# Four message-passing layers on a graph: first and last edge stage with eight slots for rows and sums, written out

## What was changed

The first and last edge stage get eight slots for rows and for sums. POOL issues the scatter of group t-7 (first stage) or t-8 (last stage) with the gather of group t; in the last four or five groups it issues one more scatter between the two halves of the gather. All indices are made once, at the start, for both keys, and `stage_index` is gone from all four edge stages. All engines of the two stages, and POOL in all edge stages, are written out without a loop. The roots of all nodes move on DVE from the start of the last edge stage to its end. Cut to its core:

```diff
-    q.rows = [sb(f"rows{k}", [P, RING, J, t.shape[1]]) for k, (t, _) in enumerate(gathers)]
-    q.index = [sb(f"index{k}", [P, RING, J], I32) for k, _ in enumerate(gathers)]
+    q.ring = ring
+    q.rows = [sb(f"rows{k}", [P, ring, J, t.shape[1]]) for k, (t, _) in enumerate(gathers)]
...
+                for index, key in ((g.src_index, g.src), (g.dst_index, g.dst)):
+                    dve.tensor_scalar(index[:, :], key[:, :], float(N - 1), None, ALU.min)
...
-def pool_edges(pool, s, g_, layer, used):
+def pool_edges(pool, s, g_, layer, used, lead=4, extra=0):
...
-    def gather(i, b):
-        pool.wait_ge(s.staged, RING * i + b + 1)
-        if beyond(i, b, RING):
+    def gather(grp, lo, hi):
+        if grp >= s.ring and lo == 0:
             for rows_read in used:
-                pool.wait_ge(rows_read, RING * (i - 1) + b + 1)
-        settle()
-        for j in range(J):
+                pool.wait_ge(rows_read, grp - s.ring + 1)
+            settle()
+        for j in range(lo, hi):
...
-    if s.totals == RING:
-        pipeline(pool, EDGE_GROUPS, [(0, gather), (4, scatter)])
-        pool.wait_ge(s.scattered, 16 * J * EDGE_GROUPS)
-        return
+    scattered = 0
+    for grp in range(EDGE_GROUPS):
+        gather(grp, 0, J // 2)
+        if grp >= EDGE_GROUPS - extra:
+            scatter(scattered)
+            scattered += 1
+        gather(grp, J // 2, J)
+        if layer == 1:
+            due = scattered < (grp - 2) // 2
+        else:
+            due = grp >= lead
+        if due:
+            scatter(scattered)
+            scattered += 1
+    for grp in range(scattered, EDGE_GROUPS):
+        scatter(grp)
+    if layer != 1:
         pool.wait_ge(s.scattered, 16 * J * EDGE_GROUPS)
...
-        s = edge_space(nc, ctx, "edges0", [(g.X[0], g.src), (g.X[0], g.dst)], D + 1)
+        s = edge_space(nc, ctx, "edges0", [(g.X[0], g.src_index), (g.X[0], g.dst_index)], D + 1, 8, 8)
...
-                pipeline(sp, EDGE_GROUPS, [(0, save), (0, load_rest(sp, nc, q)), (4, zero_along(sp, s, g, 1))])
+                in_turn(EDGE_GROUPS, [(0, save), (0, load_rest(sp, nc, q)), (8, zero_along(sp, s, g, 1))], RING)
...
-                pool_edges(pool, s, g, 0, used=(scored, h_turned))
+                pool_edges(pool, s, g, 0, used=(scored, h_turned), lead=7, extra=4)
...
-        s = edge_space(nc, ctx, "edges3", [(g.X[3], g.src)], D + 1)
+        s = edge_space(nc, ctx, "edges3", [(g.X[3], g.src_index)], D + 1, 8, 8)
...
-                pool_edges(pool, s, g, 3, used=(h_turned,))
+                pool_edges(pool, s, g, 3, used=(h_turned,), lead=8, extra=5)
...
-                roots_of_stats(dve, all_steps, g.stats, g.rstd, g.shift, all_w)
...
-                pipeline(dve, EDGE_GROUPS, [
-                    (0, stage_index(dve, s)), (4, stage_key(dve, s, g.src)), (2, moment),
+                in_turn(EDGE_GROUPS, [
+                    (4, stage_key(dve, s, g.src)), (2, moment),
                     (4, roots_alone), (4, cosines), (4, known_rows(dve, s, g)), (2, factors),
-                    (4, select(dve, s, across, e, exp_ready)), (3, signatures)])
+                    (4, select(dve, s, across, e, exp_ready)), (3, signatures)], RING)
+                roots_of_stats(dve, all_steps, g.stats, g.rstd, g.shift, all_w)
```

## The program it belongs to

```python
edge_index = jnp.stack([src, dst])
h = jnp.maximum(_layernorm(x), 0.0)
x = x + L0(h)      # scores, exp, clip; per-source sum of alpha * (h @ W.T)[dst], divided by sum of alpha
h = jnp.maximum(_layernorm(x), 0.0)
x = x + L1(h)      # per-target sum of relu(edge features mapped + h[src]), then two maps per node
h = jnp.maximum(_layernorm(x), 0.0)
x = x + L2(h)      # silu(silu([h[src], h[dst], w] @ eW1) @ eW2) summed by source, then two maps per node
h = jnp.maximum(_layernorm(x), 0.0)
# L3: h' = h @ enc_w + enc_b
#     sig = h' @ sig_w + sig_b, normalised;  msg = relu(h' @ msg_w + msg_b)
#     e = exp(sum(sig[src] * sig[dst]));  comm = per-source sum of e * msg[dst] / per-source sum of e
#     relu([h', comm] @ agg_w + agg_b) @ dec_w + dec_b
x = x + L3(h)
```

## Baseline

| what | us |
|---|---|
| median of the runs | 4274.47 |
| profiled execution: time, span | 4286.7, 4284.7 |
| POOL busy over the span | 2780.4 (65%) |
| first edge stage: first gather, last gather begun, last scatter begun | 20.09, 871.35, 917.63 |
| its preparation of later constants on DVE: last instruction | 916.74 |
| first gather of the second edge stage | 930.18 |
| last edge stage: last gather of the stage before begun | 3314.32 |
| roots of all nodes on DVE: first begun, next work of DVE begun | 3323.07, 3333.77 |
| last edge stage: first gather, last gather begun, last scatter begun | 3334.74, 3931.83, 3977.86 |

### Its profile

The page is one execution under the profiler, slowest core; times in us unless marked ns, Lnnn a source line. Parts: engine busy times, 40 slices in busy tenths (PEclk is TensorE's granted clock), DMA queues, the critical chain, the costliest instruction groups (busy, mean ns, idle before and its releaser), DMA issues. The chain is left out here.

```text
span 4284.7 us, 73985 instructions
## 1 busy us (share of the span) xinstructions
PE 3135.3 (73%) x17579; PEld 2557.1 (60%) x17579; DVE 2906.2 (68%) x12639; ACT 2178.4 (51%) x4662; POOL 2780.4 (65%) x2322
## 2 busy tenths in 40 slices
PE   1444444437777687878999998979998677777799
PEld 1433333336666455555666666669997566666698
DVE  3766666658886998966555555556665777777577
ACT  1322222225444787874544444446665354444698
POOL 4777777767777554237777777623334588887443
PEclk9666666657776899999999999989999687788899
DMA  8544444457776887745776767668785233333786
GB/s 306 101 92 91 90 91 90 90 139 203 202 197 166 206 226 199 216 155 123 150 149 149 151 149 152 141 185 245 245 245 177 33 42 43 42 43 39 222 273 231
DMA packets 440713, 652.37 MB, mean 152 GB/s; under 512 B 75786, under 2 KB 229534, under 8 KB 439288
## 3 DMA queue, kind: packets, MB, share of 16 engines
q1 hardware_dynamic: 282344, 468.85, 33.8%
q0 software_dynamic: 156800, 154.58, 25.1%
q10 hardware_dynamic: 1296, 26.16, 1.5%
HBM read 364.71 MB, written 284.62 MB: 152 GB/s over the span
## 5 line engine op out<-in xcount | busy, mean ns | idle before, releaser
L745 POOL DMA_INDIRECT sums<-edges_total,edges_scatter_to x784 | 1260.1, 1607 | 402.7 <-issue 226.5
L155 DVE BATCH_NORM_STATS2 edges_stats<-edges_rows 128x6 f32<-128x128 f32 x980 | 214.9, 280 | 565.7 <-DMA edges_rows<-x,edges_index 272.4
L917 PE MATMUL edges_p_tail<-edges_msg,edges_equal 128*128 128x256 f32 (+1 forms) x1960 | 421.0, 384 | 99.6 <-ACT edges_msg L1910 66.3
L917 PEld LDWEIGHTS edges_p_tail<-edges_msg,edges_equal 128*128 128x128 f32 x1960 | 372.2, 241 | 193.9 <-issue 94.4
L205 ACT ACTIVATE edges_rows<-edges_rows,edges_shift,edges_rstd 128x128 f32<-128x128 f32 x980 | 392.1, 481 | 181.4 <-DVE edges_shift L191 124.2
L729 POOL DMA_INDIRECT edges_rows<-sums,edges_index x392 | 383.1, 977 | 153.2 <-issue 115.2
L729 POOL DMA_INDIRECT edges_rows<-in_x,edges_index x392 | 375.2, 957 | 141.8 <-issue 113.1
L729 POOL DMA_INDIRECT edges_rows<-x,edges_index x392 | 378.2, 965 | 135.2 <-issue 115.8
L2223 POOL DMA_INDIRECT dst_rows_ahead<-sums,dst_index x196 | 185.4, 946 | 322.7 <-SPq L2208 272.3
L1045 PE MATMUL edges_p_turned<-ident,edges_rows 128*128 128x128 f32 x196 | 54.1, 430 | 460.0 <-ACT edges_rows L205 460.0
L1045 PEld LDWEIGHTS edges_p_turned<-ident,edges_rows 128*128 128x128 f32 x196 | 34.7, 215 | 469.3 <-ACT edges_rows L205 378.0
(11 more groups left out here) (303 smaller groups left out, 8427.9 us busy)
## 6 DMA issues: line engine op xcount, KB each, us to landing
sums<-zeros SPq DMA_DIRECT2D x192, 264.0 KB
nodes_t<-sums SPq DMA_DIRECT2D x98, 512.0 KB, 3.7
sums<-late_first_zeros ACTq DMA_DIRECT2D x9, 2838.0 KB, 35.9
sums<-zeros SPq DMA_DIRECT2D x192, 133.0 KB
sums<-zeros SPq DMA_DIRECT2D x192, 132.0 KB
edges_t<-sums SPq DMA_DIRECT2D x98, 258.0 KB, 4.3
nodes_t<-sums SPq DMA_DIRECT2D x98, 258.0 KB, 2.9
edges_t<-sums SPq DMA_DIRECT2D x98, 256.0 KB, 3.1
```

The lines of the kernel that those rows point to most:

```text
L155: ins = dve.bn_stats(stats[:, k, :], x)
L745: pool.indirect_dma_start(table[:, :], bass.IndirectOffsetOnAxis(ap=s.to[:, at, j:j + 1], axis=0), s.total[:, at, j, :], None, compute_op= ...
L917: ins = pe.matmul(to(j), pairs(s.equal[:, b % 2, :], k)[:, j * P:(j + 1) * P], messages(k), start=(k == j), stop=(k == J - 1))
```

## Measured

New time over old: 0.990, so faster.

The changed kernel takes 4238.48 us (median of 6 runs, 4234.84 to 4241.74), the kernel before beside it 4277.95 us (6 runs, 4271.56 to 4289.75). The ratio is 0.990, 95% interval 0.9890 to 0.9911: between 38 and 47 us less. The forecast was 53 us less and 4221 us, in a range of 4206 to 4242.

The account below looks back on a forecast made before the run. The prediction took POOL, issuing every gather and scatter, to bound both changed edge stages. Savings of 26 (first stage), 29 (last) and 2 (middle starts) less 4 at the end gave 53 us: 4274 - 53 = 4221 us, range 4206 to 4242.

Parts of the forecast that it names:

- Steady pace: First and last edge stages: POOL's 17.6 and 12.6 us per group stay; writing the loops out gives POOL nothing.
- the fill: First edge stage's start: with eight slots POOL gathers 24 more tiles of rows instead of waiting, 26 us less.
- The term of 4 us: First edge stage's end: DVE's 44.7 us preparation outlasts four scatters of about 40 us, so some 4 us show.
- Start of the last stage: Index exists, roots leave (10.7 us, about 1 us staging); gathers fill waits of 4.2 and 13.0 us: 29 us less.
- End of the last stage: Four scatters instead of five follow the last gather, saving one 2.6 us landing wait; net saving about nil.
- The 2 us forecast for the starts of the two middle edge stages: Starts of the two middle edge stages lose perhaps 1 us each, counted as 2 us less.
- The way to the other side: Last edge stage: written-out compute engines at 14 us a group, not 12.6, cost 69 us more, kernel about 4290 us.

## Review

### Why the direction and most of the sum were right, and 10 us were missing

**Main cause.** The kernel got faster because POOL, which sets the pace of both edge stages, gathers ahead while the first sum is being computed, where it used to wait. In the kernel before it waited 9.4 + 17.2 us in the first stage and 4.2 + 13.0 us in the last. With eight slots and a lead of seven or eight groups (POOL scatters the sums of a group that many groups after it gathered its rows) both stages have no such wait at all. With the lead set back to four, no scatter given back (issued one group early, between the two halves of a gather, near the end of the stage) and everything else of the change kept, POOL waited 25.6 and 14.1 us again and the kernel took 4272.45 us instead of 4238.48: 34 of the roughly 40 us are the lead and the giving back. With the long lead kept and nothing given back it took 4243.36 us, so the lead alone is 29 of them. The stage times say the same: the first edge stage took 884.7 us after and 910.1 before, and 910.5 with the lead of four.

**Steady pace, right.** The prediction held that gathers and scatters of a group cost 17.6 us in the first stage and 12.6 in the last by POOL's own instructions, that the change leaves this alone, and that writing out loops brings nothing for POOL. The scatters still take 1581 ns and the gaps 0.30 us; the kernel before with only its loops written out took 4276.55 us, 0.9997 of the kernel before.

**First stage: the fill right, the end too pessimistic.** Forecast 26 us less at the fill, and 4 us more at the end because DVE's preparation of later constants would outlast the scatters. POOL's waits at the fill fell by 26.6 us. DVE did outlast the scatters (its last instruction began at 899.43 us, the last scatter was issued until 893.59), but the first gather of the next stage came 10.9 us after that scatter, 11.0 before: DVE's later end cost nothing. POOL's waits between the last gather and the last scatter were 9.4 us (3.7, 2.5 and 3.2), 10.6 before (four of 2.6 to 2.8). Of these 27.8 us the stage gained 25.4; the rest went into gathers and gaps. The term of 4 us was wrong, and by luck it made good part of what the forecast missed in the last stage.

**Start of the last stage, right in size and half wrong in cause.** Forecast 12 us less because the indices exist already and the roots of all nodes leave the start. POOL's wait fell from 19.5 to 8.4 us. The indices made at the start of the kernel are enough for it: with them kept and the roots put back in front, POOL waited the same 8.4 us and not at all for the first sum, and the kernel took 4237.27 us. The roots hide behind nine groups of gathers.

**End of the last stage, the step that failed.** The prediction said that four scatters instead of five after the last gather save one wait of 2.6 us and that the saving there is about nil. The stage's end cost more than before instead. DVE computes the weights of a group's sum (its scores) after the statistics of the group two later, so the scatter of group 46 can't go before the last gather, that of group 48, has landed and DVE has made its statistics. POOL stood 8.1 and 3.6 us for sums and 2.6 for a landing, 14.3 us, where there were four waits of 2.6 (10.5 us) before: 3.8 us more. With four given back instead of five there were four such waits again, 10.5 us, none for a sum, and the stage took 642.7 us instead of 648.1. The prediction had counted the scatters that follow the last gather, and not asked which of them needs that gather.

**Not in the sum at all.** The roots at the end run beside POOL's last scatters, one of which took 3.46 us instead of 1.57 (all scatters of the stage 2.3 us more); with the roots at the start the stage was 2.5 us shorter. And the change from the last edge stage to the node stage takes 2.3 us longer (12.7 us instead of 10.4 from the last scatter to the first GpSimd work). It does so with the roots at the start too (12.8 us), with the lead of four (13.6 us) and not with the loops alone written out (10.3 us); its cause stays open. The 2 us forecast for the starts of the two middle edge stages didn't come: their waits are 10.9 and 16.4 us, 11.0 and 16.0 before.

So the last stage with its start brought 18 us instead of 29, the first 25 instead of 22, the middle ones nothing instead of 2: 43 instead of 53 us, where the measured interval is 38 to 47. Of the 11 us missing in the last stage, 3.8 are the waits at its end, 2.3 the scatters, 2.3 the change to the node stage; 1.8 went into gathers and gaps, and nearly 1 was missing at the start. Without the wrong 4 us of the first stage the sum would have been 57, so part of its nearness is luck.

**The way to the other side.** That the compute engines of the last stage might be slower than POOL when written out, 14 us a group, didn't happen: from 3410 to 3710 us DVE handled 27 groups, 11.1 us each, while POOL took 12.6.

### What to carry to other kernels

Where one engine sets the pace of a stage, look first at where it waits at the fill and at the end, and fill those waits with its own later work; more slots were worth the wait that they bridged, less what the longer lead cost at the end, and written-out loops nothing. At the end of a stage, follow the last result back through the program order of every engine: a scatter can only be moved ahead if its group's result doesn't stand behind the last input. One long operation taken from the start is only worth moving if somebody waits for it; making a small result early (here the indices) can free the same time.

### What the runs showed of the hardware

A POOL scatter was longer beside DVE work that shares no data with it. The timeline of the kernel after, at the end of the last edge stage: the scatter at 3911.36 took 3.46 us beside three adds and subtractions on DVE of 128x392 values with two inputs in SBUF; its neighbours took 1.55 to 1.71.

```profile
3909.49 1.57 POOL L748 DMA_INDIRECT sums<-edges_total,edges_scatter_to  x1 [0.30 <-issue]
3910.96 0.85 DVE L2349 TENSOR_TENSOR edges_all_roots<-stats 128x392 f32<-128x392 f32 x1
...
3911.36 3.46 POOL L748 DMA_INDIRECT sums<-edges_total,edges_scatter_to  x1 [0.30 <-issue]
3911.73 0.86 DVE L2350 TENSOR_TENSOR edges_all_roots<-stats 128x392 f32<-128x392 f32 x1
3912.51 0.86 DVE L2351 TENSOR_TENSOR edges_all_roots<-stats 128x392 f32<-128x392 f32 x1
...
3915.12 1.71 POOL L748 DMA_INDIRECT sums<-edges_total,edges_scatter_to  x1 [0.30 <-issue]
```

The same happened with nothing given back (2.85 us), with the lead of four (2.90 us) and with four given back (2.72 us), and didn't with the roots at the start, where the scatters of the whole stage took 309.8 us instead of 312.1. There the roots ran beside the first gathers, and one of these took 1.21 us instead of 0.94. The later, shorter instructions of the roots did less: beside them scatters took up to 1.92 us. The Trainium skill, page "SBUF — State Buffer", section "Who interferes with whom", says that a DVE instruction with two SBUF inputs contends with a GpSimd instruction that reads SBUF; the trace agrees with it here, at 1.2 to 1.9 us for one scatter.

An accumulating scatter needs 2.5 to 2.8 us from the end of its issue until the next group's may start, wherever POOL waited for nothing else at the end of a stage; once, with the lead of four, it was 3.9 us. The kernel keeps this wait because of what the Trainium skill, page "DMA: Bandwidth & Descriptors", section "Rules for kernel authors", states: an accumulating DMA reads its destination and writes it later, and another write in between is lost. The wait is hidden where gathers stand between the scatters of two groups: the two gathers of half a group of the last stage, about 2.5 us with their gaps, were enough. Only scatters back to back show it.

Unchanged code can move more than the question asked: the second edge and node stage took 976.6 to 997.5 us over seven traces, while the first edge stage repeated within 1 us. A difference of 5 us between two kernels was to be seen only in the stage that was edited.
